# Attention scores on diagonal 32x32 tiles of TensorE instead of a block-diagonal 128x128 operand

### What does this kernel compute?

```python
q = prelu(bn(conv1x1(feature, q_w), ...), q_alpha)      # k and val likewise
qr = q.transpose(0, 3, 2, 1).reshape(B * W, H, IC)
kr = k.transpose(0, 3, 1, 2).reshape(B * W, IC, H)
att = softmax(matmul(qr, kr), axis=-1)                  # one 160x160 matrix per image column
for w, d in ((d1_w, 1), (d2_w, 3), (d3_w, 5)):
    t = relu(bn(dconv(val, w, d), ...))                 # 3x3, dilation d
    branches.append(matmul(att, t.transpose(0, 3, 1, 2).reshape(B * W, H, IC)))
res = concatenate(branches, axis=0).reshape(B, W, H, 3 * IC).transpose(0, 3, 2, 1)
out = prelu(bn(conv1x1(res, o_w), ...) + feature, o_alpha)
```

### What was edited?

The score product of one set of queries becomes four products, one per group of 32 partitions, each with 32 rows and 32 columns of the array on its diagonal. GpSimd writes the scaled queries once, without zeros around them. Two semaphore increments stand behind the two waits of the scores.

```diff
-        qdiag = sb("qdiag", [128, 2, NQ, 128])
+        qcol = sb("qcol", [128, 2, NQ, IC])
...
-        CONSTS = 10 + G
+        CONSTS = 11
...
-            for g in range(G):
-                const(pool.memset(signed_quarter[IC * g:IC * g + IC, g:g + 1], 1.0))
+            const(pool.memset(signed_quarter[:, 0:1], 1.0))
...
                 pool.tensor_tensor(
-                    qdiag[:, m].rearrange("c q (g p) -> c q g p", g=G),
-                    q_img[:, bass.ds(u, 1), :].rearrange("c o (p q) -> c (o q) p", q=NQ).unsqueeze(2)
-                    .to_broadcast([128, NQ, G, IC]),
-                    signed_quarter[:, :].unsqueeze(1).unsqueeze(3).to_broadcast([128, NQ, G, IC]),
-                    ALU.mult).then_inc(qk_staged, 1)
+                    qcol[:, m], q_img[:, bass.ds(u, 1), :].rearrange("c o (p q) -> c (o q) p", q=NQ),
+                    signed_quarter[:, 0:1].unsqueeze(1).to_broadcast([128, NQ, IC]), ALU.mult).then_inc(qk_staged, 1)
...
             def scores(U, m):
                 pe.wait_ge(qk_staged, (U + 1) * 3)
+                pe.sem_inc(waited, 1)
                 for n, qs in enumerate((range(SQ), range(SQ, NQ))):
 
                     pe.wait_ge(exp_done, U * NQ + (SQ, NQ)[n])
+                    pe.sem_inc(waited, 1)
                     for a, q in enumerate(qs):
-                        mm = pe.matmul(s_ps[n][:, H * a:H * a + H], qdiag[:, m, q, :], kcol[:, m, :], start=True, stop=True)
+                        for g in range(G):
+                            rows = slice(IC * g, IC * g + IC)
+                            mm = pe.matmul(s_ps[n][rows, H * a:H * a + H], qcol[rows, m, q, :], kcol[rows, m, :],
+                                           start=True, stop=True)
                     mm.then_inc(s_done, 1)
```

### What does the profiler show before the change?

The page is one execution under the profiler, slowest core; times in us unless marked ns, Lnnn a source line. Parts: engine busy times, 40 slices in busy tenths (PEclk is TensorE's granted clock), DMA queues, the critical chain, the costliest instruction groups (busy, mean ns, idle before and its releaser), DMA issues.

```text
span 5033.7 us, 175705 instructions
## 1 busy us (share of the span) xinstructions
PE 4268.1 (85%) x64320; PEld 3325.5 (66%) x64320; DVE 2545.8 (51%) x5076; ACT 1885.4 (37%) x4165; POOL 1039.2 (21%) x1619
## 2 busy tenths in 40 slices
PE   5789779977997799877997789977999779988777
PEld 4677567766776677666776667766676667765555
DVE  3246225521552177522774247722577217767777
ACT  2233223332332254333543334423444324434444
POOL 0044004400530044201441024400343004410000
PEclk9999999999999999999999999999999999988888
DMA  8933893398239877797777977789677987779999
GB/s 222 244 95 82 230 246 80 90 239 232 75 99 255 218 235 242 226 260 206 241 246 230 258 210 242 245 235 253 209 243 226 258 226 239 244 237 349 357 347 334
DMA packets 781392, 1132.84 MB, mean 225 GB/s; under 512 B 227200, under 2 KB 442848, under 8 KB 781280
## 3 DMA queue, kind: packets, MB, share of 16 engines
q1 hardware_dynamic: 525280, 814.85, 58.0%
q10 hardware_dynamic: 256000, 316.25, 18.7%
HBM read 749.99 MB, written 317.95 MB: 212 GB/s over the span
## 4 chain that ended last, share of the span: by engine, by line
PE 59%; DMA 29%; SPq 4%; DVE 3%; issue 3%; ACT 1%; ACTq 1%; POOL 0%; DVEq 0%; POOLq 0%
DMA win<-v_padded 12%; PE ps L487 11%; DMA v_padded<-vbuf 10%; PE ps L462 10%; PE ps L489 10%; PE pr_banks L512 9%; PE ps L437 5%; DMA xbuf<-x 3%; SPq L248 3%; PE pr_banks L501 3%; DMA out<-t_img 3%; PE ps L470 3%; PE pr_banks L570 3%; PE ps L421 2%; PE pr_banks L437 2%
## 5 line engine op out<-in xcount | busy, mean ns | idle before, releaser
L823 ACT ACTIVATE prob<-ps,nmax 128x160 f32<-128x160 f32 x1600 | 527.0, 396 | 720.0 <-DVE nmax L653 720.0
L487 PE MATMUL ps<-tcol,probT 128*128 128x97 f32 x3200 | 721.0, 307 | 18.9 <-DVE obuf L673 12.9
L634 DVE SCALAR_TENSOR_TENSOR q_img<-ps,colbias,prob 128x160 f32 x320 | 159.4, 498 | 1052.4 <-ACT prob L770 1052.4
L487 PEld LDWEIGHTS ps<-tcol,probT 128*128 128x128 f32 x3200 | 486.6, 190 | 260.2 <-issue 74.5
L437 PE MATMUL ps<-win,wconv 128*32 128x160 f32 x11520 | 456.9, 312 | 229.4 <-DMA win<-v_padded 226.4
L437 PE MATMUL pr_banks<-win,wconv 128*32 128x160 f32 x11520 | 448.7, 309 | 199.6 <-DMA win<-v_padded 199.5
L370 POOL COPY kcol<-k_img 128x128 f32 (+1 forms) x320 | 94.9, 297 | 2523.8 <-ACT t_img L783 2172.2
L489 PE MATMUL ps<-tfirst,probT 128*32 128x97 f32 x12800 | 605.0, 261 | 0.0
L770 ACT ACTIVATE prob<-ps,leakbias,alphas 128x160 f32<-128x160 f32 x960 | 395.3, 481 | 545.2 <-PE ps L425 541.9
L437 PEld LDWEIGHTS ps<-win,wconv 128*32 128x32 f32 x11520 | 388.6, 113 | 296.2 <-issue 280.5
L421 PE MATMUL ps<-xbuf,wqkv 128*32 128x160 f32 x10240 | 434.9, 311 | 164.9 <-DMA xbuf<-x 111.9
(11 more groups left out here) (75 smaller groups left out, 4958.5 us busy)
## 6 DMA issues: line engine op xcount, KB each, us to landing
xbuf<-x SPq DMA_DIRECT2D x520, 640.0 KB, 7.0
win<-v_padded SPq DMA_DIRECT2D x960, 255.0 KB, 4.8
out<-zbuf ACTq DMA_DIRECT2D x200, 640.0 KB, 4.1
attended<-obuf ACTq DMA_DIRECT2D x960, 80.0 KB
t_img<-x SPq DMA_DIRECT2D x120, 640.0 KB, 8.7
out<-t_img ACTq DMA_DIRECT2D x120, 640.0 KB, 7.6
tfirst<-tcol SPq DMA_DIRECT2D x1280, 48.0 KB, 2.6
win<-attended SPq DMA_DIRECT2D x200, 240.0 KB, 3.9
```

Of the source, the lines that this page charges most:

```text
L487: pe.matmul(pv_ps[:, cols], probT[:, m, NQ + q, :], tcol[:, m, NHB - 1, :], start=True, stop=False)
L823: act.activation(prob[:, m, q], s_ps[n][:, H * a:H * a + H], ACT.Exp, bias=nmax[:, m, q:q + 1]).then_inc(exp_done, 1)
```

### How long did it take before?

| what | value |
|---|---|
| median of three runs | 5023.33 us (5020.28 to 5023.96) |
| span of the profiled execution | 5033.7 us |
| TensorE matmul busy | 4268.1 us (85%), 64320 instructions |
| VectorE, ScalarE, GpSimd busy | 2545.8, 1885.4, 1039.2 us |
| chain that ended last, by engine | TensorE 59%, DMA 29% |
| in that chain: L462 (scores), L487, L489 (attend) | 10%, 11%, 10% |
| L373 GpSimd multiply into `qdiag`, 128x640 | x320, 1608 ns each, 514.6 us |
| the stretch 320 to 520 us (a column stage, nothing projected) | TensorE busy 195.05 of 200 us, DMA share 0.33, granted clock 0.98 |

### What was predicted before the run?

TensorE was taken to bound the attention stage. Shape changes add 8 us in plain and 40 us in projecting slots, GpSimd gives 10 us back: +38 us, 5061 us; predicted 5060 us, range 5005 to 5140.

### Faster or slower?

The kernel now needs 0.92% more time.

The changed kernel takes 5067.93 us (median of five runs, 5056.30 to 5082.94), against 5023.33 us before (five runs, 5016.87 to 5032.29): a ratio of 1.0092, 95% interval 1.0067 to 1.0116. The profiled execution has a span of 5079.2 us against 5033.7 us.

The account below looks back on a forecast made before the run.

Parts of the forecast that it names:

- The prices per slot: Added time from the tile-shape changes: 0.07 us in 120 plain slots (8 us), 0.13 plus half of 0.14 in 200 projecting (40 us).
- TensorE sets the pace of a slot: Attention stage: TensorE has no gap from one column block to the next; VectorE, ScalarE and GpSimd wait for it.
- Forty instructions in four overlapped column groups take 1.39 us, like the ten before: Score products of a block: forty at 34.7 ns each take 1.39 us, against 1.46 or 1.40 us for the ten.
- Leaving costs 0.14 us, all of it ahead of the next product: Change from 32-column score tiles to what follows: about 0.14 us, making 1.53 us from scores to next start.
- Entering costs nothing from attend, 0.07 us from the projection's transposes: Change of shape into the scores: an estimated half of 0.14 us, charged only in the 200 projecting slots.
- The strongest way to a faster kernel: Scores enter from attend's like shape, saving 0.14 us in 120 slots; leaving is free; with GpSimd's 10 us, 4996 us.
- GpSimd's smaller multiply gives back 10 us at image starts: Multiply of 160 instead of 640 elements saves about 1.2 of 1.6 us, waited for only at image starts: 10 us.
- Tiles in different rows do not overlap when they write one bank (6%): Rival for the scores: forty at 139 ns take 5.56 us, 4.1 more in 320 slots, about 6330 us; chance 6%.

### Why was the prediction right?

It said 5060 us, 5005 to 5140, slower; 5067.93 us was measured, against 5023.33 before. The main cause is the one it named: the array is as busy as before, and the scores, now in a tile shape of their own, pay for the change of shape. A slot without projection grew by 0.085 us and one with projection by 0.28 us. Column stages without projection grew by 9.5 us (8 were forecast for their slots), those with it by 45.9 us (40 forecast).

That the total came within 8 us is in part luck. The prices per slot were put too low, at 0.07 and 0.20 us: at the measured ones 120 and 200 slots make 66 us, not 48. The stages grew by less because the first slots of an image did not grow: from the first scores to the fifth, the five images with projection took 142.2 us in sum before and 141.5 after.

**TensorE sets the pace of a slot.** Right. The 0.085 us by which the scores and transposes of a plain slot grew is the growth of the whole slot, 5.390 to 5.474 us.

**Forty instructions in four overlapped column groups take 1.39 us, like the ten before.** Right. In the records of single instructions four tiles start about 7 ns apart and the next four 136 ns later; the 128x128 products also came every 136 ns. The fourfold smaller tiles replace instructions one by four and win nothing on the array.

**Leaving costs 0.14 us, all of it ahead of the next product.** Size nearly right in slots without projection (plain ones), place wrong: 0.10 us falls ahead of the transposes (1.49 against 1.39 us) and 0.055 us among them, because their second load is late too. In projecting slots leaving costs 0.19 us where 0.13 was put: 0.09 ahead of the projection and 0.10 inside its products. That is the mis-sized term.

**Entering costs nothing from attend, 0.07 us from the projection's transposes.** The second was 0.09 us. The first was wrong in kind: entering from attend (the product with the convolved values) became cheaper. Before, the first two full score products stood 0.24 us apart instead of 0.136, since the second 128-column load was late; with tiles the first two groups of four stand 0.16 apart. So 0.08 us comes back in a plain slot, which is why it grew by only 0.085. The sum held this without naming it: it set the forty instructions at 1.39 us where the ten before had taken 1.46. The strongest way to a faster kernel that the prediction gave, entering from attend for less and leaving for nothing, had its first half right; leaving for nothing did not happen.

**GpSimd's smaller multiply gives back 10 us at image starts.** Right in place and nearly in size. The multiply fell from 1.61 to 0.54 us, the wait from the last convolution product to the first score from 3.41 to 2.67 us (6 us in eight images), that to the first transposes from 79.2 to 69.8 us in sum. With 32x32 tiles but the 640-element multiply kept, the slots were those of the changed kernel and the first wait was 3.68 us.

**Tiles in different rows do not overlap when they write one bank (6%).** Not so here: four of them, writing four groups of 32 partitions of one bank, overlapped at 136 ns per four. The measurement decides against the reading of the Trainium skill's TensorEngine Tiling (Array Packing), Gotcha 1: PSUM Pressure, by which they would have run apart.

That the shape change is the cause is shown by runs, not only argued. With column tiles of all 128 rows the kernel took 5070.16 us: the projecting slots were as slow, while the plain slots, where attend has the same shape, took 5.39 us in the mean against 5.474 with 32x32 tiles, with equally many instructions. In every other one of them the scores followed attend after 0.19 us instead of 0.30; in the rest, behind the branch of the program's loop, TensorE's queue came too late for that. With the transposes set between the halves of the scores, one more departure and return cost 0.28 to 0.33 us a slot against the same order of full products. With only the semaphore increments added to the kernel before, the slots did not move. Nor did the changed kernel lack instructions or data at that place: in the slot read, TensorE's queue had gone past the transposes 0.35 us before their first weight load started, and what they read had been complete for 3 us. The Trainium skill, TensorEngine Tiling (Array Packing), Key Properties, says that changing the tiling mode drains TensorE; the trace agrees, with the next load starting behind a 0.25 us gap instead of 0.13 us ahead.

Open: the increments-only kernel measured 0.36% (0.07 to 0.65) above the kernel before, of which its trace places 2 us. And the column stages (+55.4 us) and the shorter waits for their first scores (6 us) make about +49 us; the row stages and the last stage vary by 18 and 24 us between the kernels here, so the last 10 us of the sum can't be assigned.

### What carries over to other kernels?

Four 32-column tiles side by side took as long as one 128-column product (136 ns), so cutting a block-diagonal product into its four blocks saved no TensorE time here. A gain would need tiles that fill more of the array, or an engine upstream that was the limit; neither was tried. Count the changes of tile shape around a product, and give it the shape of its neighbours where that is free. TensorE's busy time hides such stalls: compare the starts of consecutive groups and look at whether the next weight load begins ahead of its matmul. Where slots differ, as behind a loop's branch, compare their means too: a median can show one kind alone (5.34 us where the mean was 5.39).

### What did the runs show of the hardware?

- Leaving a 32-column tile shape for a 128-column one delays not only the next product but one or two behind it: 0.10 us and 0.055 us before and among the transposes, 0.09 and 0.10 us before and among the projection's products.
- Two successive groups of 128x32 tiles can follow each other without that price: scores cut into such tiles started 0.19 us after eight attend matmuls in every other plain slot, against 0.30 us where the shape changed to 32x32 or to 128x128.
- A semaphore increment in TensorE's queue lasts 51 ns and hid behind running matmuls inside the slots when added to the kernel before; there only the two at an image's start, on an idle engine, showed, as 0.27 us.
- TensorE's instruction queue can run out of lead behind a loop's branch: with scores in 128x32 tiles, the slots that begin behind the branch took 5.42 to 5.60 us, the others 5.34.
